# Other places in the queue for layer weights, one up-projection chunk ahead of the third tile, query and key parts in two writes

**Trace summary.** The page is one execution under the profiler, slowest core; times in us unless marked ns, Lnnn a source line. Parts: engine busy times, 40 slices in busy tenths (PEclk is TensorE's granted clock), DMA queues, the critical chain, the costliest instruction groups (busy, mean ns, idle before and its releaser), DMA issues. The chain is left out here.

```text
span 2898.0 us, 60270 instructions
## 1 busy us (share of the span) xinstructions
PE 2346.2 (81%) x17688; PEld 1857.3 (64%) x17688; DVE 1674.8 (58%) x4528; ACT 1481.8 (51%) x3068; POOL 576.9 (20%) x2121
## 2 busy tenths in 40 slices
PE   1798717999999999999999999947449927759998
PEld 0566514767777776777777767744349914539998
DVE  2466445778787777877877878732235445542221
ACT  0344304767677676776767767724114304424332
POOL 2011221324233232332323224210000011000000
PEclk9699756999999999999999999979659958869999
DMA  5321024555545555455554555300114324410000
GB/s 93 84 72 42 1 55 90 110 90 101 101 94 109 95 103 101 91 109 93 104 100 89 111 91 105 67 12 17 32 54 165 113 41 97 90 58 36 0 0 22
DMA packets 257348, 220.25 MB, mean 76 GB/s; under 512 B 75184, under 2 KB 248240, under 8 KB 257200
## 3 DMA queue, kind: packets, MB, share of 16 engines
q1 hardware_dynamic: 251440, 217.07, 36.0%
q0 software_dynamic: 768, 1.57, 0.5%
q10 hardware_dynamic: 4992, 0.02, 0.1%
HBM read 150.53 MB, written 68.03 MB: 75 GB/s over the span
## 5 line engine op out<-in xcount | busy, mean ns | idle before, releaser
L1026 DVE TENSOR_REDUCE vit_mx<-vit_ps 128x4 f32<-128x1024 f32 x384 | 468.4, 1220 | 48.6 <-PE vit_ps L551 46.6
L831 ACT ACTIVATE vit_pt<-vit_ps 128x512 f32<-128x512 f32 x768 | 416.6, 594 | 96.4 <-PE vit_ps L572 93.0
L664 PE MATMUL vit_ps<-vit_w,vit_hid 128*128 128x192 f32 x1536 | 293.5, 335 | 0.6 <-ACT vit_hid L861 0.6
L664 PEld LDWEIGHTS vit_ps<-vit_w,vit_hid 128*128 128x128 f32 x1536 | 244.8, 190 | 22.4 <-issue 12.4
L81 POOL TENSOR_TENSOR vit_rt<-vit_rt 128x2 f32<-128x2 f32 x384 | 74.4, 194 | 832.5 <-DVE vit_rt L966 812.5
L861 ACT ACTIVATE vit_hid<-vit_ps,vit_b 128x256 f32<-128x256 f32 x384 | 176.2, 475 | 92.7 <-PE vit_ps L652 83.1
L551 PE MATMUL vit_ps<-vit_ks,vit_qs 48*128 48x256 f32 x1536 | 199.5, 339 | 17.9 <-DMA vit_ks<-query_key_parts 10.3
L590 PE MATMUL vit_ps<-vit_pt,vit_va 128*32 128x256 f32 x3072 | 211.8, 394 | 1.0 <-ACT vit_pt L831 0.4
L572 PE MATMUL vit_ps<-vit_qs,vit_ks 64*128 64x256 f32 x1536 | 185.0, 306 | 31.8 <-ACT vit_pt L831 31.8
L551 PEld LDWEIGHTS vit_ps<-vit_ks,vit_qs 48*128 48x128 f32 x1536 | 118.9, 191 | 120.3 <-issue 69.6
L572 PEld LDWEIGHTS vit_ps<-vit_qs,vit_ks 64*128 64x128 f32 x1536 | 133.1, 194 | 63.8 <-ACT vit_pt L831 35.4
(11 more groups left out here) (389 smaller groups left out, 5597.1 us busy)
## 6 DMA issues: line engine op xcount, KB each, us to landing
query_key_parts<-vit_cq SPq DMA_DIRECT2D x128, 384.0 KB, 3.1
vit_qs<-query_key_parts SPq DMA_DIRECT2D x384, 96.0 KB, 3.3
vit_ks<-query_key_parts SPq DMA_DIRECT2D x384, 96.0 KB, 4.4
moe_w<-in_moe_w_dram SPq DMA_DIRECT2D x16, 768.0 KB, 4.5
moe_w<-in_moe_w_dram SPq DMA_DIRECT2D x16, 576.0 KB, 5.1
query_key_parts<-tok_cq SPq DMA_DIRECT2D x16, 384.0 KB, 3.0
query_key_parts<-l_cq SPq DMA_DIRECT2D x16, 384.0 KB, 2.7
tok_qs<-query_key_parts SPq DMA_DIRECT2D x48, 96.0 KB, 3.0
```

The source lines that it names most:

```text
L664: last = mm(ps[:, 5, t * D:(t + 1) * D], hid[:, m, t * P:(t + 1) * P], w2[:, m, :], start=(m == 0), stop=(m == FC - 1))
L831: go(pt[:, hd, :, :].rearrange("p t s -> p (t s)"), ps[:, 3 + a, :], ACT.Exp, scale=SCALE).then_inc(p_ready, 1)
L1026: v.tensor_reduce(mx[:, p // HALF, p % HALF, :], ps[:, 0:2, :].rearrange("p a (t s) -> p (a t) s", t=T), AX.X, ALU.max).then_inc(mx_done, 1)
```

**Timings so far.**

| | before |
|---|---|
| time, median of 3 runs | 2896.4 us (2891.42 to 2901.6) |
| profiled execution, its own time | 2899.81 us |
| span of the profile | 2898.0 us |
| mean granted clock of TensorE, share of full speed | 0.895 |
| TensorE matmul busy | 2346.2 us (81%) |
| VectorE busy | 1674.8 us (58%) |
| ScalarE busy | 1481.8 us (51%) |
| GpSimd busy | 576.9 us (20%) |
| DMA, mean rate over the span | 76 GB/s |

**Task.**

```python
for l in range(8):
    out = out + msa(layernorm(out, ln1_g[l], ln1_b[l]), qw[l], qb[l], kw[l], kb[l], vw[l], vb[l])
    t = layernorm(out, ln2_g[l], ln2_b[l])
    t = gelu(t @ w1[l].T + b1[l], approximate=False)
    out = out + (t @ w2[l].T + b2[l])
```

**Change tried.** It has five parts. (1) In the last but one turn of a `vit` layer, the load of the next layer's first norm (`ln_loads`) is issued at the head of the turn, behind a wait for the last reader of the old values; it was issued behind the stacked reads. (2) The projection weights (`load_compact`) are issued behind `read_max(i, 0)` instead of in front of it. (3) In `vit`, the third up-projection chunk on TensorE, and its activation on ScalarE, stand in front of the third query/key tile. (4) In `tok` and `l1` (`layers == 1`), the parts are written in two steps, tiles 0 and 1 and then tile 2, the second with a semaphore of its own. (5) In `tok`, `mlp_out` on VectorE stands in front of the last maxima.

```diff
             def write_parts(u):
 
                 wait_from(sp, stacked, u * REP)
-                sp.wait_ge(hi_ready, (u + 1) * TILES_QK)
                 flat = scratch.rearrange("a (m p) s -> a p m s", p=P)
-                sp.dma_start(flat[0], cq[:, 0, :, :].bitcast(F32)).then_inc(parts_out, 16)
-                sp.wait_ge(lo_ready, (u + 1) * TILES_QK)
-                sp.dma_start(flat[1], cq[:, 1, :, :].bitcast(F32)).then_inc(parts_out, 16)
+                for m0, m1, out in ((0, 2, parts_out), (2, 3, parts2_out)) if layers == 1 else ((0, 3, parts_out),):
+                    sp.wait_ge(hi_ready, u * TILES_QK + m1)
+                    sp.dma_start(flat[0][:, m0:m1, :], cq[:, 0, m0:m1, :].bitcast(F32)).then_inc(out, 16)
+                    sp.wait_ge(lo_ready, u * TILES_QK + m1)
+                    sp.dma_start(flat[1][:, m0:m1, :], cq[:, 1, m0:m1, :].bitcast(F32)).then_inc(out, 16)
 
             def read_stacks(u, which):
 
                 if 0 in which:
                     sp.wait_ge(parts_out, 32 * (u + 1))
                 for i in which:
+                    if i == 1 and layers == 1:
+                        sp.wait_ge(parts2_out, 32 * (u + 1))
...
                     load_twice(sp, ln2, wd["ln2"], l, 2, ln2_loaded)
+                if not last and b == B - 2:
+                    sp.wait_ge(xn_ready, 2 * (l + 1) * B)
+                    load(sp, ln_loads, l + 1, ln_loaded)
                 if not first or b > 0:
                     write_max(i - 1, 1)
...
                 if more:
                     read_stacks(i + 1, (1,))
+                read_max(i, 0)
                 if not last and b == B - 2:
-                    load(sp, ln_loads, l + 1, ln_loaded)
                     load_compact(sp, l + 1)
-                read_max(i, 0)
                 if not last and b == B - 2:
                     sp.wait_ge(v_ready, (l + 1) * B)
...
                 if back3 and tok:
                     mlp_input_t(i - 3)
+                if back3 and vit:
+                    mlp_up(i - 3, (2,))
                 if nxt:
                     project(i + 1, (2,), c3)
                 if back3:
-                    mlp_up(i - 3, range(2 if vit else 0, 5))
+                    mlp_up(i - 3, range(3 if vit else 0, 5))
...
-                wait_from(act, parts_out, 32 * u)
+                wait_from(act, parts2_out if 2 in tiles and layers == 1 else parts_out, 32 * u)
                 act.wait_ge(proj_done, u * TILES_QK + tiles[-1] + 1)
...
                 if back3 and vit:
-                    hidden(i - 3, (0, 1))
+                    hidden(i - 3, (0, 1, 2))
                 if nxt:
                     high_parts(i + 1, (2,))
                 if back3:
-                    hidden(i - 3, range(2 if vit else 0, FC))
+                    hidden(i - 3, range(3 if vit else 0, FC))
...
                 if tok and back2:
                     projected(i - 2)
+                if tok and back3:
+                    mlp_out(i - 3)
                 if now:
                     maxima(i, 5)
                 if nxt:
                     values(i + 1, (c + 1) % COPIES)
                 if now:
                     negated(i, 1)
-                if tok and back3:
-                    mlp_out(i - 3)
```

More of the change, by code:

```diff
@@ L199, in attention_stage @@
         w2_loaded, b2_loaded = sem("mlp_out_weights_loaded"), sem("mlp_out_bias_loaded")
-        ln2_loaded = sem("ln2_loaded")
+        ln2_loaded, parts2_out = sem("ln2_loaded"), sem("parts2_out")
         v_loaded, ones_loaded = sem("value_weights_loaded"), sem("ones_loaded")
```

**Estimate beforehand.** The prediction took TensorE to set the pace in vit, with only its idle time to be won. The terms 26 + 22 + 7 = 55 us, taken from 2896.4 us, gave 2841 us, range 2815 to 2876 us.

**Outcome.** Faster: a run takes 2.8% less time than it did.

| | before | after |
|---|---|---|
| time, median of the runs beside each other | 2897.69 us (2891.42 to 2901.6) | 2814.49 us (2809.0 to 2821.87) |
| ratio, 95% interval | | 0.9716 (0.9683 to 0.975) |
| span of the profile | 2898.0 us | 2807.5 us |
| mean granted clock of TensorE | 0.895 | 0.912 |
| TensorE matmul busy | 2346.2 us | 2298.9 us |

The kernel is 83 us faster, 28 us more than the 55 us that were forecast, and lies 0.5 us under the low end of the range. TensorE executes the same 17688 matmuls, yet its busy time is 47 us less.

What follows compares the result with a forecast made beforehand.

Steps and rivals of the forecast that it cites:

- That TensorE sets the pace of `vit`: In the eight-layer vit stage TensorE was taken as the pace setter, busy 373 to 375 of every 400 us.
- That only TensorE's idle time can be won there: In vit, at a clock share of 0.98, only TensorE's idle time was said to be winnable, as its waits list.
- The earlier norm load, 26 us of waiting to be taken back: At vit layer changes, loading norm weights at the turn's head was to win 26 of TensorE's 31.8 us behind exponentials.
- That the projection weights can follow the maxima: In vit, projection weights loaded after the maxima were to stay well ahead of the next turn's projection; no separate gain given.
- The third up-projection chunk moved into the short gaps before the third query/key tile, 22 us: In vit, five matmuls of the chunk were to fill 64 short gaps totalling 35.6 us; 22 us counted as won.
- `tok` and `l1`, 7 us for the split writes and the earlier output step: Shorter waits for key rows and transposed input in tok and l1 were to give 7 us for both edits.
- The way to the other side: In vit, a later third tile delays key rows, 1 us more in each of 64 units: about 2960 us; slower, chance 0.05.

**Why the prediction was right in direction and short by 28 us.**

The main cause of the gain is that two kinds of long wait of TensorE went away, each with a clock drop behind it: at the seven layer changes of `vit` (the two moves of weight loads in SyncE's queue, alone, take that stage from 1500 to 1458 us, 42 of the 82 us that the stages lost; the whole kernel's time fell by 51 us, 44 to 59), and in `tok` and `l1` (22 and 14 us, from writing the query and key parts in two steps and, in `tok`, from an earlier MLP output step of VectorE).

**That TensorE sets the pace of `vit`:** right. With the norm load alone moved, the 31.8 us behind the exponentials fell to 1.4 us, and the kernel's time by 27 us (18 to 35).

**That only TensorE's idle time can be won there:** wrong. With all parts changed its busy time in `vit` fell by 23.5 us as well, for the same matmuls. The prediction read a clock share of 0.98 over 400 us, an average in which the drops at the layer changes don't show.

**The earlier norm load, 26 us of waiting to be taken back:** right in mechanism, too small. The term, set down for both moves of loads, measured 42 to 51 us. The clock was left out of the sum. In the kernel before, the two stretches of 20 us around a layer change look like this, and the wait that stands in the second:

```profile
1108.60:1128.60 20.00, 19.25 (x164) 15.15 (x167) 15.76 (x45) 14.13 (x28) 6.30 (x25) 1.00 0.46 91
1128.60:1148.60 20.00, 15.20 (x105) 11.30 (x98) 9.97 (x28) 9.94 (x21) 1.64 (x5) 0.74 0.39 61
```

```profile
1134.01 1.27 PE L572 MATMUL vit_ps<-vit_qs,vit_ks 64*128 64x256 f32 x4 [4.24 <-ACT vit_pt L831]
```

TensorE had run at full clock; it sat idle for 4.24 us, and the share of the stretch fell to 0.74, which means that about half of it was granted 1.2 GHz instead of 2.4. A group of four matmuls that takes 0.40 us elsewhere in that stage took 1.27 us, more than the clock alone makes of it; the eight matmuls behind it (L537) took 1.97 us instead of 1.11. The Trainium skill, "TensorE: Matmul & The Clock Gate", Part 1, says that the throttled state is the default and that activity releases it. These rows agree: the share was 1.00 in the busy stretch and 0.74 in the one with the wait. With both loads moved, every stretch of 20 us around the seven layer changes has a share of 1.00, and matmul busy in `vit` is 1355 us instead of 1374 us for the same matmuls: 19 us that no list of waits shows.

**That the projection weights can follow the maxima:** right, but its gain was priced at nothing. With the norm load alone moved, the scores for the exponentials waited 10.4 us in seven times for the maxima, which were queued behind those weights; the kernel before has no such row, presumably because the longer stall covered it. With the weights moved too, that wait was gone, and the stage fell by another 8 us (the whole kernel's time by more; how much stays open). The waits for key rows rose to 17.1 us, from 7.0 to 11.6 us in kernels with `vit` unchanged. So the two moves gave 42 us or more where 26 had been set down.

**The third up-projection chunk moved into the short gaps before the third query/key tile, 22 us:** this step failed. Moved alone, the chunk gave a ratio of 0.9995 (0.9978 to 1.0011). The gaps fell from 35.6 to 5.8 us, and the waits for maxima, key rows and exponentials rose by 32 us. VectorE's next maxima came no sooner, so a gap of 0.54 us before the tile became one of 0.48 us before the scores. The prediction had named this return ("waits for stacked operands or maxima") and counted 13.6 of the 35.6 us for it; it was all of it. With both loads moved, adding the chunk and the rest leaves `vit` at 1454.5 instead of 1458.5 us, a difference within the scatter of that stage. That the sum for `vit`, 48 us, came near the measured 46 was luck: the loads were put too low and the chunk too high, by about as much.

**`tok` and `l1`, 7 us for the split writes and the earlier output step:** this is the term that made the miss; it measured 36 us. Between the profiles before and after, the three rows of waits that the prediction named fell by 19 us in the two stages, and TensorE's busy time, which it had not counted, by 25 us. Two writes alone took 13 us off `l1` and 5 off `tok`, the output step alone 12 off `tok`, and together they took 22 off `tok`, 5 more than the two alone add up to, which is within the scatter of single profiles. In `l1` the wait for key rows fell by 6 to 7 us and matmul busy by 6 to 9 us, so by these sums about half of the gain is the clock again. That the clock costs matmul time there was shown by adding thrown-away matmuls in that wait: the kernel's own matmuls fell from 153 to 136 us.

**The way to the other side,** key rows pushed past the start of every turn: the waits for key rows in `vit` rose from 10.3 to 16.3 us only.

**What to carry to other kernels.**

When TensorE waits some microseconds once per unit or layer, price the wait and the matmuls that follow it: here the same matmuls took 19 us less in `vit` and 6 to 9 us less in `l1` when such waits went or shrank. Before filling a short gap in front of one instruction, look who releases the instructions after it, and whether that engine can come sooner too; here it could not, and 30 us of filled gaps gave nothing that the kernel's time shows. A small load that stood behind others in a shared queue was worth moving to the point where its last reader is done. And a queue can hold a second wait behind the first, which shows only when the first is gone.

**What the runs showed of the hardware.**

The clock drop was in the rows of before (in `vit` at each of the seven layer changes, where TensorE waited 4.3 us on average, a share of 0.74 to 0.83 over 20 us), but the prediction gave it no price. In `l1`, where the waits for key rows were 3.5 us on average, the clock also fell. In the kernel before, after a wait there of 2.92 us, 16 matmuls that took 1.07 us at other places of the stage took 1.91 us; the share was 1.00 over the 8 us from 2440 us on and 0.79 over the next 8 us:

```profile
2449.20 0.80 PE L551 MATMUL l_ps<-l_ks,l_qs 48*128 48x256 f32 x4 [2.92 <-DMA l_ks<-query_key_parts]
...
2450.76 1.91 PE L590 MATMUL l_ps<-l_pt,l_va 128*32 128x256 f32 x16
...
2463.65 1.07 PE L590 MATMUL l_ps<-l_pt,l_va 128*32 128x256 f32 x16
```
